# Token rows with their domain number in one fetch, and the first attention's norm inside the token loop

**Profiler page.** How to read it: one execution, slowest core, us unless ns; L and a number is a source line. 1 busy time by engine, 2 the same in 40 slices (tenths; PEclk the granted TensorE clock), 3 DMA queues, 4 the chain that set the end, 5 groups by cost and what they waited for, 6 DMA issues and landing times. The chain is left out here.

```text
span 1521.3 us, 26215 instructions
## 1 busy us (share of the span) xinstructions
PE 1344.6 (88%) x9088; PEld 1169.7 (77%) x9088; DVE 919.2 (60%) x1927; ACT 648.5 (43%) x1213; POOL 519.7 (34%) x444
## 2 busy tenths in 40 slices
PE   6899999999677886289999963999999999999996
PEld 4589999998675776077887842888888888888885
DVE  3647888788786443757777765444444544444542
ACT  2335444444242444113444541444545544444542
POOL 6300000000033576130000013555666665566653
PEclk9799999999867899589999985999999999999998
DMA  2200000000141232500000042444455554444432
GB/s 59 91 8 15 8 15 8 0 1 1 57 139 35 65 100 88 160 8 8 1 1 2 2 156 83 92 104 97 97 104 121 108 115 105 97 98 102 101 58 28
DMA packets 51734, 96.40 MB, mean 63 GB/s; under 512 B 9081, under 2 KB 36226, under 8 KB 49346
## 3 DMA queue, kind: packets, MB, share of 16 engines
q0 software_dynamic: 29600, 45.91, 15.5%
q1 hardware_dynamic: 22050, 49.38, 10.1%
HBM read 67.08 MB, written 28.18 MB: 63 GB/s over the span
## 5 line engine op out<-in xcount | busy, mean ns | idle before, releaser
L1936 POOL DMA_INDIRECT out<-f_y,f_slot_i x128 | 211.6, 1653 | 196.5 <-ACT f_y L2038 168.5
L1927 POOL DMA_INDIRECT f_rows<-xn_rows,f_slot_i x128 | 137.2, 1071 | 53.6 <-issue 35.0
L2077 DVE TENSOR_TENSOR f_hid<-f_p_value,f_silu 128x512 f32<-128x512 f32 x128 | 88.3, 690 | 105.4 <-PE f_p_value L71 105.4
L71 PE MATMUL f_p_y<-f_w_hi,f_hid_hi 128*128 128x256 f32 x512 | 149.4, 292 | 0.0
L2029 ACT CAST f_hid_hi<-f_hid 128x512 fp32r<-128x512 f32 x128 | 79.4, 621 | 154.1 <-DVE f_hid L2077 154.1
L71 PE MATMUL f_p_y<-f_w_lo,f_hid_hi 128*128 128x256 f32 x512 | 143.3, 280 | 0.0
L71 PE MATMUL f_p_y<-f_w_hi,f_hid_lo 128*128 128x256 f32 x512 | 143.2, 280 | 0.0
L2082 DVE TENSOR_TENSOR f_hid_lo<-f_hid,f_hid_hi 128x512 fp32r<-128x512 f32 x128 | 88.9, 694 | 69.3 <-ACT f_hid_hi L2029 66.5
L854 POOL MEMSET f_combine<- 128x16 f32 x1 | 0.1, 126 | 329.8 <-POOLq L119 329.8
L71 PEld LDWEIGHTS f_p_y<-f_w_hi,f_hid_hi 128*128 128x128 f32 x512 | 96.2, 188 | 4.3 <-ACT f_y L2038 1.4
L71 PEld LDWEIGHTS f_p_y<-f_w_hi,f_hid_lo 128*128 128x128 f32 x512 | 97.5, 190 | 0.0
(11 more groups left out here) (384 smaller groups left out, 4051.2 us busy)
## 6 DMA issues: line engine op xcount, KB each, us to landing
f_w<-in_f_w SPq DMA_DIRECT2D x16, 1024.0 KB, 5.4
f_w<-in_f_w SPq DMA_DIRECT2D x16, 512.0 KB, 5.4
f_w_raw<-in_f_w SPq DMA_DIRECT2D x9, 512.0 KB, 3.8
a_w_raw<-in_a_w SPq DMA_DIRECT2D x8, 256.0 KB, 2.5
xn_rows<-f0a_ln_xn SPq DMA_DIRECT2D x4, 512.0 KB, 5.7
f_x_hi<-y_rows SPq DMA_DIRECT2D x4, 512.0 KB, 7.3
f_x_lo<-y_rows SPq DMA_DIRECT2D x4, 512.0 KB, 7.9
out<-all_h SPq DMA_DIRECT2D x1, 2048.0 KB, 12.3
```

Source lines behind the costliest of these rows:

```text
L71: mm = pe.matmul(out, lhs, rhs, start=first and n == 0, stop=last and n == len(pairs) - 1)
L1927: pool.indirect_dma_start(out=rows[cc][:, q, :], out_offset=None, in_=rows_d, in_offset=slots(e, HALF * cc + q)).then_inc(rows_in[cc], 16)
L1936: pool.indirect_dma_start(out=out_rows, out_offset=slots(e, b), in_=y[cc][:, q, :], in_offset=None, compute_op=ALU.add).then_inc(added[b], 16)
L2077: dve.tensor_tensor(hid[f % 2][:], p_value[f % 2][:], silu[f % 2][:], ALU.mult)\
```

**Timings so far.**

| | 30 to 48 us | 60 to 75 us | 75 to 90 us |
|---|---|---|---|
| TensorE busy | 16.63 | 12.87 | 15.00 |
| VectorE busy | 11.42 | 10.81 | 3.98 |
| ScalarE busy | 5.47 | 6.65 | 3.44 |
| granted clock | 1.00 | 0.52 | 1.00 |
| DMA engines' busy share | 0.19 | 0.41 | 0.00 |

**Computes.**

```python
def _layernorm(x, axis=-1, eps=1e-05):
    m = jnp.mean(x, axis=axis, keepdims=True)
    v = jnp.var(x, axis=axis, keepdims=True)
    return (x - m) / jnp.sqrt(v + eps)

def _L0_tok_ref(token_ids, domain_map, emb_table, W_exp, W_proj):
    base = emb_table[token_ids]          # 2048 tokens, rows of 256 f32
    dom = domain_map[token_ids]
    out = base
    for d in range(n_domains):           # 8 domains
        mask = (dom == d)[..., None].astype(base.dtype)
        expanded = jnp.einsum('bsd,ed->bse', base, W_exp[d])
        corr = jnp.einsum('bse,de->bsd', expanded, W_proj[d])
        out = out + 0.1 * corr * mask
    return out

h = _L0_tok_ref(x, L0_tok_domain_map, L0_tok_emb_table, L0_tok_W_exp, L0_tok_W_proj)
h = h + _L0_attn_ref(_layernorm(h, axis=-1), ...)
h = h + _L0_ffn_ref(_layernorm(h, axis=-1), ...)
h = h + _L1_attn_ref(_layernorm(h, axis=-1), ...)
h = h + _L1_ffn_ref(_layernorm(h, axis=-1), ...)
```

**Modification.** The host appends the domain number to each token's row of the embedding table, so that a row has 257 words, and one indirect DMA for each block fetches both. The rows go into a ring of eight buffers, and no longer into h. The class `Tokens` stands in for the attention's `Norm`: its loops hold the token work of block t and the norm of block t - 8 (transposed one step later), square root and reciprocal are taken for four blocks at a time, and the token's four products have one PSUM bank each, since the norm uses the other four. The token stage's own clearing and barrier are gone. The attention's weight loads now stand behind the token's loads on the same queue, and the attention's small inputs are loaded behind the sixth block. The token's buffers share their memory with two later tiles of the attention.

```diff
-def build_tokens(nc, c, h, stats, ids_d, dmap_d, emb_d, wexp_d, wproj_d):
...
-        def _(pool):
-            pool.wait_ge(ids_in, 16)
-            for s in range(S):
-                at = bass.IndirectOffsetOnAxis(ap=ids[:, s:s + 1].bitcast(U32), axis=0)
-                pool.indirect_dma_start(out=h[:, s, :], out_offset=None, in_=emb_d, in_offset=at)\
-                    .then_inc(row_in[s], 16)
-                pool.indirect_dma_start(out=dom[:, s:s + 1], out_offset=None, in_=dmap_d, in_offset=at)\
-                    .then_inc(row_in[s], 16)
...
-                    stats.rows(dve, t - 4)
     sp.close()
...
+class Tokens(Norm):
+    ROWS = 8
+    LAG = 8
+
+    def __init__(self, sp, room, c, h, stats, x_hi, x_lo, banks, ids_d, emb_d, wexp_d, wproj_d):
+        self.p_base, self.p_exp, self.p_kept, self.p_corr = banks[0:4]
+        super().__init__(sp, c, h, stats.mv, x_hi, x_lo, True, banks[4:])
+        self.takes, self.sources = stats, (ids_d, emb_d, wexp_d, wproj_d)
+        self.ids = room.sb("ids", [P, S], I32)
+        self.rows = [room.sb(f"rows{i}", [P, F + 1], I32) for i in range(self.ROWS)]
+        self.dom, self.keep = room.sb("dom", [P, S]), room.sb("keep", [P, S, NDOM])
+        self.wexp, self.wproj = room.sb("wexp", [P, K, F]), room.sb("wproj", [P, K, F])
+        self.base_t = [room.sb(f"base_t{i}", [P, K, P]) for i in range(2)]
+        self.kept = [room.sb(f"kept{i}", [P, F]) for i in range(2)]
+        self.kept_t = [room.sb(f"kept_t{i}", [P, K, P]) for i in range(2)]
+        self.ids_in, self.domain_in = sp.sem("tok_ids_in"), sp.sem("tok_domain_in")
+        self.row_in = [sp.sem(f"tok_row_in{i}") for i in range(self.ROWS)]
+        self.dom_ok, self.keep_ok = sp.sem("tok_dom_ok"), sp.sem("tok_keep_ok")
+        self.base_turned, self.base_copied = sp.sem("tok_base_turned"), sp.sem("tok_base_copied")
+        self.expanded, self.masked = sp.sem("tok_expanded"), sp.sem("tok_masked")
+        self.kept_turned, self.kept_copied = sp.sem("tok_kept_turned"), sp.sem("tok_kept_copied")
+        self.corrected, self.added = sp.sem("tok_corrected"), sp.sem("tok_added")
+        self.aggregated, self.tok_taken = sp.sem("tok_aggregated"), sp.sem("tok_taken")
+
+    def row(self, s):
+        return self.rows[s % self.ROWS][:, 0:F].bitcast(F32)
+
+    def arrived(self, engine, s):
+        engine.wait_ge(self.row_in[s % self.ROWS], 16 * (s // self.ROWS + 1))
+
+    def sync(self, sync):
+        ids_d, emb_d, wexp_d, wproj_d = self.sources
+        sync.dma_start(self.ids[:], ids_d).then_inc(self.ids_in, 16)
+        sync.dma_start(self.wexp[:], wexp_d).then_inc(self.domain_in, 16)
+        sync.dma_start(self.wproj[:], wproj_d).then_inc(self.domain_in, 16)
+
+    def gpsimd(self, pool):
+        pool.wait_ge(self.ids_in, 16)
+        for s in range(S):
+            wait(pool, self.added, s - self.ROWS + 1)
+            pool.indirect_dma_start(out=self.rows[s % self.ROWS][:], out_offset=None, in_=self.sources[1],
+                                    in_offset=bass.IndirectOffsetOnAxis(ap=self.ids[:, s:s + 1].bitcast(U32), axis=0))\
+                .then_inc(self.row_in[s % self.ROWS], 16)
+
+    def tensor(self, pe):
+        ident = self.c["ident"]
+        pe.wait_ge(self.domain_in, 32)
+        for t in range(S + self.LAG + 1):
+            if t < S:
+                self.arrived(pe, t)
+                wait(pe, self.base_copied, t)
+                for k in range(K):
+                    mm = pe.transpose(self.p_base[:, k * P:(k + 1) * P], self.row(t)[:, k * P:(k + 1) * P], ident[:])
+                mm.then_inc(self.base_turned, 1)
+            if 0 <= t - 2 < S:
+                s = t - 2
+                pe.wait_ge(self.masked, s + 1)
+                wait(pe, self.kept_copied, s)
+                for k in range(K):
+                    mm = pe.transpose(self.p_kept[:, k * P:(k + 1) * P], self.kept[s % 2][:, k * P:(k + 1) * P],
+                                      ident[:])
+                mm.then_inc(self.kept_turned, 1)
+            if 0 <= t - 1 < S:
+                s = t - 1
+                pe.wait_ge(self.base_copied, s + 1)
+                wait(pe, self.masked, s)
+                accumulate(pe, self.p_exp[:, 0:F], [(self.base_t[s % 2][:, k, :], self.wexp[:, k, :])
+                                                    for k in range(K)]).then_inc(self.expanded, 1)
+            if t >= self.LAG + 1:
+                s = t - self.LAG - 1
+                pe.wait_ge(self.xn_ok, s + 1)
+                wait(pe, self.lo_ok, s - len(self.bank) + 1)
+                for k in range(K):
+                    mm = pe.transpose(self.bank[s % len(self.bank)][:, k * P:(k + 1) * P],
+                                      self.xn[:, s % self.slots, k * P:(k + 1) * P], ident[:])
+                mm.then_inc(self.turned, 1)
+            if 0 <= t - 3 < S:
+                s = t - 3
+                pe.wait_ge(self.kept_copied, s + 1)
+                wait(pe, self.added, s)
+                accumulate(pe, self.p_corr[:, 0:F], [(self.kept_t[s % 2][:, k, :], self.wproj[:, k, :])
+                                                     for k in range(K)]).then_inc(self.corrected, 1)
+
+    def scalar(self, act):
+        def halves(bank):
+            return bank[:, 0:F].rearrange("p (k c) -> p k c", k=K)
+
+        for t in range(S + self.LAG + 2):
+            if t < S:
+                act.wait_ge(self.base_turned, t + 1)
+                wait(act, self.expanded, t - 1)
+                act.copy(self.base_t[t % 2][:], halves(self.p_base)).then_inc(self.base_copied, 1)
+            if 0 <= t - 2 < S:
+                s = t - 2
+                act.wait_ge(self.kept_turned, s + 1)
+                wait(act, self.corrected, s - 1)
+                act.copy(self.kept_t[s % 2][:], halves(self.p_kept)).then_inc(self.kept_copied, 1)
+            if t >= self.LAG + 2:
+                s = t - self.LAG - 2
+                act.wait_ge(self.turned, s + 1)
+                act.copy(self.columns(self.x_hi, s), self.turned_bank(s)).then_inc(self.hi_ok, 1)
+            if t % 4 == 3 and 1 <= t // 4 <= CH:
+                q = t // 4 - 1
+                four = slice(4 * q, 4 * q + 4)
+                act.wait_ge(self.var_ok, q + 1)
+                act.activation(self.std[:, four], self.var[:, four], ACT.Sqrt).then_inc(self.std_ok, 1)
+
+    def vector(self, dve):
+        for t in range(S + self.LAG + 3):
+            if t < S:
+                self.arrived(dve, t)
+                dve.tensor_copy(self.dom[:, t:t + 1], self.rows[t % self.ROWS][:, F:F + 1]).then_inc(self.dom_ok, 1)
+                dve.wait_ge(self.dom_ok, t + 1)
+                dve.tensor_scalar(self.keep[:, t, :], self.c["iota_p"][:, 0:NDOM], self.dom[:, t:t + 1], 0.1,
+                                  ALU.is_equal, ALU.mult).then_inc(self.keep_ok, 1)
+            if t % 4 == 0 and 2 <= t // 4 < CH + 2:
+                q = t // 4 - 2
+                four = slice(4 * q, 4 * q + 4)
+                dve.wait_ge(self.std_ok, q + 1)
+                dve.reciprocal(self.rstd[:, four], self.std[:, four]).then_inc(self.rstd_ok, 1)
+                dve.wait_ge(self.rstd_ok, q + 1)
+            if 0 <= t - self.LAG < S:
+                s = t - self.LAG
+                wait(dve, self.turned, s - 3)
+                dve.tensor_scalar(self.xn[:, s % self.slots, :], self.h[:, s, :], self.mv[:, s, 0:1],
+                                  self.rstd[:, s:s + 1], ALU.subtract, ALU.mult).then_inc(self.xn_ok, 1)
+            if 0 <= t - 1 < S:
+                s = t - 1
+                dve.wait_ge(self.expanded, s + 1)
+                dve.wait_ge(self.keep_ok, s + 1)
+                wait(dve, self.kept_turned, s - 1)
+                dve.tensor_tensor(self.kept[s % 2][:].rearrange("p (d e) -> p d e", e=DEXP),
+                                  self.p_exp[:, 0:F].rearrange("p (d e) -> p d e", e=DEXP),
+                                  self.keep[:, s, :].unsqueeze(2).to_broadcast([P, NDOM, DEXP]),
+                                  ALU.mult).then_inc(self.masked, 1)
+            if 0 <= t - 3 < S:
+                s = t - 3
+                dve.wait_ge(self.corrected, s + 1)
+                dve.tensor_tensor(self.h[:, s, :], self.row(s), self.p_corr[:, 0:F], ALU.add).then_inc(self.added, 1)
+            if 0 <= t - self.LAG - 2 < S:
+                s = t - self.LAG - 2
+                dve.wait_ge(self.hi_ok, s + 1)
+                dve.tensor_tensor(self.columns(self.x_lo, s), self.turned_bank(s),
+                                  self.columns(self.x_hi, s).bitcast(F32), ALU.subtract).then_inc(self.lo_ok, 1)
+            if 0 <= t - 3 < S:
+                s = t - 3
+                dve.wait_ge(self.added, s + 1)
+                dve.bn_stats(self.takes.stats[:, s, :], self.h[:, s, :]).then_inc(self.tok_taken, 1)
+                dve.wait_ge(self.tok_taken, s + 1)
```

(42 more changed lines are left out.)

**Predicted.** Fetching and TensorE were taken to bound the token loop almost together. The loop's 1 to 2 us and the 9 won behind it made 10.8 us: 1523.1 - 10.8 = 1512.3 us, range 1508.0 to 1517.0 us.

**After the run.** New time over old: 0.9949, so faster.

The changed kernel took 1516.91 us, the median of seven runs (1514.36 to 1519.06), the kernel before beside it 1523.12 us, of seven runs as well (1521.85 to 1528.18). The ratio is 0.9949, with a 95% interval from 0.9937 to 0.9962: 7.8 us less, 5.8 to 9.6 by the interval; the medians lie 6.2 us apart. The profiled execution took 1518.44 us, its span is 1516.6 us; it is one of the longer ones of the changed kernel.

The account below looks back on a forecast made before the run.

Parts of the forecast that it names:

- The sum: First projection near 60 us, 10 to 11 us earlier, from the loop's gain and the work removed behind the loop.
- The forecast of a gain over 0.5%: Whole kernel: faster by over 0.5% was given a chance of 0.82, within 0.5% 0.15, slower 0.03.
- halving the fetches frees only some 0.3 us a block: Token loop: steps of 2.49 us could fall only some 0.3 us before TensorE binds; norm transposes take back about 0.2 us.
- The steady pace: Token loop: 2.22 us a step where a block was already there, read from 35.35 to 37.57 us in the kernel before.
- The loop's gain of 1 to 2 us: Token loop: gains only 1 to 2 us in all, one of them from a first block that starts earlier.
- These forecast steps: Merged token loop: some 2.25 us a step until the norm joins, 2.5 to 2.6 us behind it.
- the 1 us of the first block: Start of the token loop: the first block starts earlier, giving one of the loop's 1 to 2 us.
- Behind the loop the mechanism and the size: Last variance to first projection: about half the norm's blocks and the barrier fall away, near 8 us; about 7 remain of 16.
- All behind it is unchanged, so the gain should reach the end: From the first projection on: unchanged and TensorE-bound, so the full 10.8 us should arrive at the end.

**Why the prediction was right or wrong.**

**The sum held, in part by luck.** The first projection was forecast near 60 us, 10 to 11 us earlier; it began at 60.77 us, 9.65 us earlier than the 70.42 us of before. The direction and the range (1508 to 1517 us) held too, the latter barely: the changed kernel took 1516.91 us, and measured again, beside a kernel before of 1526.47 us, 1518.57 us. The forecast of a gain over 0.5% held as barely, with a ratio of 0.9949 (0.9937 to 0.9962).

**The main cause of the faster kernel is the fetch.** With two fetches a block, GpSimd paced the token loop at 2.49 us a step. With the fetch changed alone, old stages and barrier kept, the 15 steps took 2.08 us each, the first block came 0.9 us sooner, and the first projection began at 63.14 us: 7.3 of the 9.65 us. In timed runs that kernel was 6.0 us faster than the one before, where the whole change brought 7.8 us. The step that failed is "halving the fetches frees only some 0.3 us a block". It was 0.41 us in the mean: 6.3 us over the loop, where the 0.27 us between 2.49 and 2.22 us would give 4 us, and 0.9 us more for the first block. The steady pace was read nearly right (2.17 us against 2.22 us); what the forecast left out are the first steps, in which not all products of a step have begun and which took as little as 1.16 us.

**The loop's gain of 1 to 2 us did not come, as three terms were wrong.** The last variance stands at 54.36 us, where it was 54.33 us. First, the steps gained more than was forecast: 3.2 us over 15 steps, at 2.17 us until the norm joins and 2.38 us behind it, against 2.25 and 2.5 to 2.6 us. (These forecast steps by themselves give about 2 us, and with the 1 us of the first block about 3 us, not 1 to 2 us.) Second, the first block was to start 1 us earlier and was turned 0.9 us later, at 10.43 instead of 9.52 us. The attention's weights, 768 KB behind the token's loads, had been put at nothing; with them loaded later the first block was turned at 8.74 us. Third, from the last turned block to the last variance it is 9.7 us and no longer 7.4 us, as VectorE and TensorE do norm work of older blocks between the last token steps: the last three variances come 1.7 us apart. This term was not in the forecast.

**What the merge pays and wins.** Against the kernel with the single fetch alone, where the last variance stood at 47.07 us, merging costs the loop 7.3 us: 1.8 us for the later first block, 3.1 us for 15 steps at 2.28 instead of 2.08 us, with two more transposes in each of the later ones, and 2.4 us behind the last turned block. Behind the loop the mechanism and the size were right: about 7 us were forecast from the last variance to the first projection instead of 16; it took 6.4 us instead of 16.1. So merging wins 9.7 us there and pays 7.3 us in the loop, 2.4 us net.

**How much falls to each half depends on the order.** With the norm merged and two fetches kept, the first projection began at 68.62 us, only 1.8 us earlier than before. In that run TensorE stood idle for 4.14 us, waiting for domain numbers that came late while 1672 KB of the attention's inputs were loaded (DMA share 0.95), and two steps took 5.9 us longer than the fetches' pace. Without that stall the merge by itself would have won some 7 us: an estimate from steps of 2.50 us, which no run tested. Fetch and merge would then draw on the same slack, as the norm's transposes would have run while TensorE waited for fetches. What is shown is that the fetch alone suffices for three quarters of the gain, and that the merge adds 2.4 us to it.

**"All behind it is unchanged, so the gain should reach the end" was right of the work and wrong of the time.** The forecast gain was 10.8 us at the end; by the ratio it is 7.8 us (5.8 to 9.6). The profiled execution lost 4.9 of its 9.65 us behind the first projection, 2.7 of them in one stretch of the first mixture of experts, in which TensorE turns the combining weights and multiplies them by biases. With the same instructions it took 17.46 us at half clock (1.2 GHz) throughout, against 14.75 us with the clock at 0.62 of full in the mean. TensorE had stood idle from 469.7 to 474.5 us just ahead of it. That the granted clock decides in this stretch, and not the changed code, two runs show. With a delay of 2.9 us ahead of the first projection and all else as in the changed kernel, the stretch took 14.81 us, and all behind the first projection 1451.9 us instead of 1455.8 us. With 24 transposes of the identity, whose result is not read, put into the idle time ahead of the stretch, it took 12.92 us at 0.76, and the kernel 1511.19 us.

How much of the loss belongs to the change stays open. An estimate for all behind the first projection is the mean of a kernel's timed runs less the profiled start of its first projection. Compared with the kernel before, this is longer by 2.5 and 0.9 us for the changed kernel (measured twice), by 0.8 us with the delay, 2.2 us with the weights loaded later and 0.5 us with the fetch alone, and shorter by 1.3 us with two fetches in the merged loop. Single runs of one kernel scatter with a standard deviation of 1.3 to 3.3 us. So half or more of the 4.9 us is that one execution's, and 1 to 2 us may be systematic: the stretch took 17.46 us in all four profiled executions with the merged loop and neither delay nor added transposes, and 14.75 and 14.83 us in the two with the old stages. Nor is the clock the only source of such differences: when the changed kernel was profiled again, one gather of an expert's rows let TensorE wait 2.75 us instead of some 0.5 us, at 520.9 us, and the clock fell only after that.

The Trainium skill (TensorE: Matmul & The Clock Gate, Part 1, What's actually happening) says that the clock gate's measuring runs freely and is not reset when a kernel starts, so that the point of a transition depends on where in it the work lands. The scatter of single runs (1514.36 to 1519.06 us for the changed kernel) agrees; that the stretch took the same 17.46 us in four executions out of four is not what a transition point left to chance would suggest, so these few traces do not settle it.

**What to carry to other kernels.**

Read a loop's next bound from all engines' work per step, then run the cheap half of a two-part change alone: here removing 16 small fetches brought three quarters of the gain, and moving the norm into the loop then added only 2.4 us, because a loop bound by TensorE charges for work that moves into it. Where both halves live off the same waiting time, their gains do not add, and what a half is worth depends on which comes first. Look also at what large loads do to small fetches issued at the same time: here they cost TensorE nothing where the fetches ran blocks ahead, and it stood idle for 4 us where they did not. A microsecond won at the front of a long kernel arrives at the end only on the average: where TensorE waits in short gaps, the places at which its clock rises and falls, and a late gather, can take or give several microseconds, and a single profile of each kernel must not be read as their difference. Where the clock stays at half through a stretch of dependent small products, transposes whose result is not read, put into the gap ahead of it, are worth a try.

**What the runs showed of the hardware.**

- An indirect fetch of 128 rows of 257 words occupied GpSimd no longer than one of 256 words or of a single word: 0.94 to 0.97 us for each fetch after the first, with 0.30 us until the next.
- 768 KB of plain loads, issued on another queue just behind the token's own, delayed the first gathered rows by 1.7 to 2.3 us (first block turned at 8.74 us without them, at 10.43 and 11.06 us with them in two executions of the changed kernel).
- While 1672 KB of plain loads were under way (DMA share 0.95 from 24 to 31 us), a fetch of one word for each of 128 rows, which GpSimd began at 24.66 us, released TensorE only at 31.12 us; the median from issue to landing of these fetches was 2.4 us.
- The same instructions took 17.46, 14.81 and 12.92 us at mean granted clocks of 0.50, 0.62 and 0.76: with 24 more transposes in the idle time ahead, a stretch became 4.5 us shorter.
